# Weight buffers taken in the order they come free, the recurrence's filler products spread to its last reads, and an earlier context split at the end of each attention block

## What was changed

A unit now goes to the home whose tenant has the earliest last step (`homes`), and the waits, the loads and the laid-down split steps go by that. The recurrence's 116 products are spread over 34 steps in place of 32, so that some are left beside the reads behind the last inflow. In the last head of each block, the split of the previous head's context goes ahead of the exponents on ScalarE and ahead of the normalising on VectorE.

```diff
@@ -149,6 +149,19 @@
 UNIT_AT = {unit: n for n, unit in enumerate(UNITS)}
 
 
+def homes():
+
+    home, tenant = [], {}
+    for n, unit in enumerate(UNITS):
+        slot = n if n < RING else min(tenant, key=lambda i: (LAST_STEP[UNITS[tenant[i]]], tenant[i]))
+        home.append((slot, tenant.get(slot), 1 + sum(at == slot for at, *_ in home)))
+        tenant[slot] = n
+    return home
+
+
+HOMES = homes()
+
+
 def split_steps():
 
     first_high = {0: "recur", 1: "recur", 2: "wo", 3: "norm2", 4: "fk", 5: "fr"}
@@ -162,7 +175,7 @@
             continue
         step = max(step, first - 2, STEP_AT[("turn", 0)])
         if n >= RING:
-            free = LAST_STEP[UNITS[n - RING]] + 1
+            free = LAST_STEP[UNITS[HOMES[n][1]]] + 1
 
             late = STEPS[free][0][0] in ("head", "mlp") and STEPS[free - 1][0][0] != "turn"
             step = max(step, min(free + late, first - 1), free)
@@ -286,25 +299,29 @@
 
     def wait_raw(eng, n):
 
-        eng.wait_ge(raw_loaded[n % RING], 16 * (n // RING + 1 + SLOT_LOADS[n % RING]))
+        slot, _, times = HOMES[n]
+        eng.wait_ge(raw_loaded[slot], 16 * (times + SLOT_LOADS[slot]))
 
     def load_unit(sp, n):
-        if n >= RING:
-            wait_user(sp, UNITS[n - RING])
+        slot, tenant, _ = HOMES[n]
+        if tenant is not None:
+            wait_user(sp, UNITS[tenant])
         else:
-            for unit in [u for u, slot, _ in EARLY if slot == n][-2:]:
+            for unit in [u for u, at, _ in EARLY if at == slot][-2:]:
                 wait_user(sp, unit)
-        sp.dma_start(raw[n % RING][:, :], w_in[len(EARLY) + n]).then_inc(raw_loaded[n % RING], 16)
+        sp.dma_start(raw[slot][:, :], w_in[len(EARLY) + n]).then_inc(raw_loaded[slot], 16)
 
     def split_high(act, kind, number):
         for n in HIGH_AT.get((kind, number), ()):
             wait_raw(act, n)
-            nc.scalar.activation(w_high[n % RING][:, :], raw[n % RING][:, :], ACT.Copy).then_inc(w_hi, 1)
+            slot = HOMES[n][0]
+            nc.scalar.activation(w_high[slot][:, :], raw[slot][:, :], ACT.Copy).then_inc(w_hi, 1)
 
     def split_low(dve, kind, number):
         for n in LOW_AT.get((kind, number), ()):
             dve.wait_ge(w_hi, n + 1)
-            nc.vector.tensor_tensor(w_low[n % RING][:, :], raw[n % RING][:, :], w_high[n % RING][:, :].bitcast(F32),
+            slot = HOMES[n][0]
+            nc.vector.tensor_tensor(w_low[slot][:, :], raw[slot][:, :], w_high[slot][:, :].bitcast(F32),
                                     ALU.subtract).then_inc(w_lo, 1)
 
     def biased_low(dst, src, hi, bias, done):
@@ -359,7 +376,7 @@
         pe.wait_ge(w_lo, UNIT_AT[unit] + 1)
 
     def parts(unit):
-        return w[UNIT_AT[unit] % RING]
+        return w[HOMES[UNIT_AT[unit]][0]]
 
     def key(pe, u, half):
 
@@ -545,13 +562,16 @@
     AHEAD = 2
     OWN_LAG, MEAN_LAG, CENTER_LAG, VAR_LAG = 4, 7, 7, 11
 
-    RECUR_PRODUCTS = [C * (3 + 2 * len(RECUR_HEADS)) * p // NP for p in range(NP + 1)]
+    PRODUCTS = C * (3 + 2 * len(RECUR_HEADS))
+    RECUR_PRODUCTS = [min(PRODUCTS, PRODUCTS * p // (NP + 2)) for p in range(NP + READ_LAG + 1)]
 
     def recur_outs(u):
 
         ends = [(kind, head, C * n + C - 1) for n, (kind, head) in
                 enumerate([("g", 1), ("g", 2), ("g", 3)] + [(kind, head) for head in RECUR_HEADS for kind in "kv"])]
         low, high = (RECUR_PRODUCTS[2 * v] for v in (max(u - 1, 0), u))
+        if u == NU:
+            high = PRODUCTS
         return [(kind, head) for kind, head, end in ends if low <= end < high]
 
     def pair_of(t, p):
@@ -1035,9 +1055,8 @@
 
         pe.wait_ge(sel_loaded, 16 * 2)
         for p in range(NP + READ_LAG):
-            if p < NP:
-                for n in range(RECUR_PRODUCTS[p], RECUR_PRODUCTS[p + 1]):
-                    early_product(n)
+            for n in range(RECUR_PRODUCTS[p], RECUR_PRODUCTS[p + 1]):
+                early_product(n)
             if p >= READ_LAG and (p - READ_LAG) % 2:
                 c, q = divmod((p - READ_LAG) // 2, NJ)
                 if p == READ_LAG + 1:
@@ -1215,8 +1234,10 @@
             query_out(g)
             if g % H:
                 prob_out(g - 1)
+            if g % H == H - 1:
+                context_high(g - 1)
             exponent(g)
-            if g % H:
+            if 0 < g % H < H - 1:
                 context_high(g - 1)
             for u in heads_done("k", halves_made(g)):
                 s.key_out(act, u)
@@ -1310,8 +1331,10 @@
             if g % H:
                 s.split_low(dve, "head", g - 1)
             maximum(g)
+            if g % H == H - 1:
+                context_low(g - 1)
             normalise(g)
-            if g % H:
+            if 0 < g % H < H - 1:
                 context_low(g - 1)
             for u in heads_done("v", halves_made(g)):
                 s.value_out(dve, u)
```

## The program it belongs to

```python
# recurrent block, per sequence: 32 heads, a 16x16 state each
def step(s, rkvw):
    r_t, k_t, v_t, w_t = rkvw
    a = k_t[..., :, None] * v_t[..., None, :]
    out = jnp.einsum('bhi,bhij->bhj', r_t, u * a + s)
    return a + w_t[..., :, None] * s, out
...
x1 = x + og * g @ Wo.T
...
# two attention layers, 16 heads of 128 each; keys and values come from the same context
qh = (q_in @ wq + bq).reshape(b, q_len, H, K)
kh = (kv_in @ wk + bk).reshape(b, t, H, K)      # plus one bias key
vh = (kv_in @ wv + bv).reshape(b, t, H, K)      # plus one bias value
weights = softmax(einsum('bqhk,bthk->bhqt', qh, kh) / sqrt(K))
x = x + einsum('bhqt,bthk->bqhk', weights, vh).reshape(b, q_len, H * K) @ wo + bo
...
x = x + gelu(layer_norm(x) @ w_fc1 + b_fc1) @ w_fc2 + b_fc2
```

## The kernel as it stood

| what | value |
|---|---|
| time, median of 3 runs (lowest to highest) | 483.02 us (478.29 to 483.74) |
| the profiled execution: its time, span of its slowest core | 478.48 us, 476.6 us |
| TensorE: matmul busy, weight load busy | 436.3 us (92%), 375.3 us (79%) |
| VectorE, ScalarE busy | 290.2 us (61%), 207.9 us (44%) |
| chain of work that ended last | TensorE 67%, VectorE 18%, ScalarE 6% of the span |
| splitting a unit: high part on ScalarE, low part on VectorE | 1056 ns, 1219 ns, 60 times each |

### One profiled run, no edit

One profiled execution on the slowest core, in us unless ns is written; L12 is line 12 of the kernel. 1 busy time (PEld: TensorE's weight loads), 2 busy tenths in 40 slices (PEclk: granted clock), 3 DMA queues, 4 the chain that ended last, 5 costly groups with the idle time before them and its releaser, 6 DMA issues.

```text
span 476.5 us, 7352 instructions; the slowest of 8 cores (470.5 to 476.6 us)
## 1 busy us (share of the span) xinstructions
PE 436.3 (92%) x2770; PEld 375.3 (79%) x2770; DVE 290.2 (61%) x567; ACT 207.9 (44%) x501; POOL 19.1 (4%) x21
## 2 busy tenths in 40 slices
PE   7999999989986999999999998889979995889996
PEld 5867888756653688888999998868969995879996
DVE  3642286999995558165566666665654643366553
ACT  1613222211120527146565666465754643266661
POOL 0000000412220000000000000000000000000000
PEclk8998999999996999999999999999998998899999
DMA  7999546677691112212146308320191056304301
GB/s 195 339 317 304 165 138 167 173 201 216 209 246 70 45 44 67 67 54 79 46 128 198 118 4 277 127 81 1 49 304 47 1 177 201 109 1 135 130 1 44
DMA packets 20945, 62.87 MB, mean 132 GB/s; under 512 B 2352, under 2 KB 3504, under 8 KB 20912
## 3 DMA queue, kind: packets, MB, share of 16 engines
q1 hardware_dynamic: 20912, 62.42, 42.4%
HBM read 61.36 MB, written 1.05 MB: 131 GB/s over the span
## 4 chain that ended last, share of the span: by engine, by line
PE 67%; DVE 18%; ACT 6%; issue 4%; DMA 3%; SPq 0%; DVEq 0%; ACTq 0%
PE psum L1396 15%; PE psum L1342 12%; PE psum L907 11%; PE psum L406 3%; PE psum L1359 3%; PE psum L422 3%; DVE r_inflow L744 3%; DVE r_m L754 2%; DVE r_sx L754 2%; PE psum L1378 2%; PE psum L1368 2%; PE psum L391 2%; DMA r_v_rep<-v_home 2%; PE psum L375 2%; PE psum L916 2%
## 5 line engine op out<-in xcount | busy, mean ns | idle before, releaser
L307 DVE TENSOR_TENSOR w_lo<-raw,w_hi 128x1024 fp32r<-128x1024 f32 x60 | 72.5, 1219 | 4.8 <-ACT w_hi L302 3.2
L1396 PE MATMUL psum<-a_c_hi,w_hi 128*128 128x256 f32 x192 | 57.7, 300 | 7.2 <-DVE a_c_lo L311 4.6
L1342 PE MATMUL psum<-a_h_hi,w_hi 128*128 128x256 f32 x192 | 56.0, 292 | 8.5 <-DVE w_lo L307 6.6
L302 ACT ACTIVATE w_hi<-raw 128x1024 fp32r<-128x1024 f32 x60 | 62.0, 1056 | 0.0
L1396 PE MATMUL psum<-a_c_hi,w_lo 128*128 128x256 f32 x192 | 54.9, 286 | 0.0
L1396 PE MATMUL psum<-a_c_lo,w_hi 128*128 128x256 f32 x192 | 54.9, 286 | 0.0
L1342 PE MATMUL psum<-a_h_lo,w_hi 128*128 128x256 f32 x192 | 54.5, 284 | 0.0
L1342 PE MATMUL psum<-a_h_hi,w_lo 128*128 128x256 f32 x192 | 54.5, 284 | 0.0
L1168 ACT ACTIVATE a_prob<-psum,a_neg_max 128x128 f32<-128x128 f32 x64 | 22.9, 363 | 62.0 <-DVE a_neg_max L1250 62.0
L1396 PEld LDWEIGHTS psum<-a_c_hi,w_hi 128*128 128x128 f32 x192 | 37.4, 195 | 13.3 <-issue 13.3
L1342 PEld LDWEIGHTS psum<-a_h_hi,w_hi 128*128 128x128 f32 x192 | 36.7, 191 | 11.2 <-DVE w_lo L307 7.0
(11 more groups left out here) (177 smaller groups left out, 862.4 us busy)
## 6 DMA issues: line engine op xcount, KB each, us to landing
raw<-in_weights SPq DMA_DIRECT2D x78, 512.0 KB, 6.0
whole<-in_weights SPq DMA_DIRECT2D x18, 512.0 KB, 11.9
r_v_rep<-v_home SPq DMA_DIRECT2D x32, 256.0 KB
x<-in_x SPq DMA_DIRECT2D x1, 512.0 KB, 6.0
r_ctx<-in_ctx SPq DMA_DIRECT2D x1, 512.0 KB, 7.2
v_home<-r_gate SPq DMA_DIRECT2D x4, 128.0 KB
out<-x SPq DMA_DIRECT2D x2, 256.0 KB, 2.1
r_mix<-in_mix SPq DMA_DIRECT2D x1, 320.0 KB, 8.5
```

What stands on the lines that cost most here:

```text
L302: nc.scalar.activation(w_high[n % RING][:, :], raw[n % RING][:, :], ACT.Copy).then_inc(w_hi, 1)
L307: nc.vector.tensor_tensor(w_low[n % RING][:, :], raw[n % RING][:, :], w_high[n % RING][:, :].bitcast(F32), ALU.subtract).then_inc(w_lo, 1)
L1342: mm = nc.tensor.matmul(dst, wp[a][:, off + c * P:off + c * P + P], src[b][:, c, :], start=c == 0 and i == 0, stop=c == C - 1 and i == len ...
L1396: mm = nc.tensor.matmul(out_bank(c), wp[a][:, PIECE + c * P:PIECE + c * P + P], src[b][:, :], start=False, stop=last and c % 2 == 1 and i ...
```

## A guess before measuring

TensorE, 92% busy, was taken to bound the attention; 8.5 + 1 + 2 + 2 = 13.5 us, taken as 12 since some would return as other waits, gave 471 us, between 464 and 478 us 8 times in 10.

## Measured

New time over old: 0.9684, so faster.

| what | before | after |
|---|---|---|
| time, median of 4 runs each (lowest to highest) | 482.90 us (478.29 to 483.74) | 467.19 us (465.79 to 478.37) |
| ratio, 95% interval | | 0.9684 (0.9602 to 0.9766) |
| profiled execution: span of its slowest core | 476.6 us | 463.9 us |
| spans of the eight cores | 470.5 to 476.6 us | 458.9 to 463.9 us |

The kernel became 3.2% faster. Cores of a die at times run at a lower granted clock, which lengthens an execution (in the one of 478.37 us two cores stood at 0.926 and 0.929 in the mean): the ratio leaves that one out, and the experiments, where every kernel had such cores, are read by their ratios and by the stretches of the attention.

A forecast was written before the change was run, and what follows sets the result against it.

The forecast's parts named there:

- the two splits: Queries of heads 24 and 31: splits come a step sooner, the 6.6 us wait goes; worth about 8.5 us.
- the step on the recurrence: Recurrence: fewer products per step bring VectorE's awaited read forward 1.5 us; with the end gap, 2 us in the sum.
- The context split: Low-context waits, 4.6 us in three places, including the turns between the blocks and behind head 31: about 2 us go.
- The homes at the turn between the blocks: Three splits instead of five ahead of the last probabilities, three moved into head 14's step: about 1 us net.
- the seven products left for the end: End of recurrence: they shorten TensorE's 6.7 us idle gap but may not hold the clock; 0.5 to 1 us.
- The way to the other side: Head 14's packed splits and the moved context split delay scores and exponents; waits for probabilities cancel the gains: 485 us.

## Review

### Why the prediction was right, and where it was not

The forecast was 471 us (464 to 478); the kernel took 467.19 us in place of 482.90. The main step, the two splits, came as forecast; the step on the recurrence did not, and that the total came near is in part luck.

**The main cause: two splits of weights stood one step too late in the programs of ScalarE and VectorE.** In the kernel before, TensorE stood still ahead of the query of head 24 and of head 31 until VectorE had made the low part of that head's weights, 6.6 us in the two together, and then in most cases ran on at a low clock. The chain ahead of head 31's query, ScalarE, VectorE and TensorE in the kernel before (start us, us, engine, line, operation):

```profile
395.67 0.47 ACT L1182 ACTIVATE a_c_hi<-psum,cols 128x256 fp32r<-128x256 f32 x1
396.02 1.06 ACT L302 ACTIVATE w_hi<-raw 128x1024 fp32r<-128x1024 f32 x1
397.27 1.21 DVE L307 TENSOR_TENSOR w_lo<-raw,w_hi 128x1024 fp32r<-128x1024 f32 x1
398.54 0.39 PE L1342 MATMUL psum<-a_h_hi,w_hi 128*128 128x256 f32 x1 [3.21 <-DVE w_lo L307]
```

The high part starts right behind the context's, with no idle time ahead of it: ScalarE didn't wait for the load, which had landed 5.6 us ahead; it had only come to this instruction. The step was laid down before the program ran, from the last use of the home's tenant and one step of reserve. With the new homes alone the kernel took 488.32 us where the one before took 498.41 (ratio 0.979), and both waits were gone. With the new homes and the old split steps it took 497.52 us and both waits stayed, though the two units' data then lay there 17.2 and 24.1 us ahead of their splits. With the old homes and only these two splits moved one step forward it took 488.63 us (ratio 0.9839), and both waits were gone. So it is the place of the split that counts, not the arrival of the data; the new homes matter because the rule derives the place from them. The Trainium skill's page "Trainium Architecture — The Big Picture" (section Inside one NeuronCore) says that each engine runs its own instruction stream and meets the others only through semaphores; these runs agree, as a unit that had landed 24.1 us before was still waited for until ScalarE's and VectorE's programs came to it.

**The size of it came out, as the step was priced by its length and not by the wait; the figure itself had no working.** The forecast was 8.5 us for the two heads. The lines it went by, an output product at 346.67, 351.77 and 361.70 us, give steps of 5.10 and 9.93 us, so 4.83 us a step and 9.7 for two; for the 8.5 it gave no reason. The 9.93 is also 0.25 us too long, as the chain shows only the end of that last product, which began at 361.45. The steps from head 23's scores to head 25's and from 30's to 31's took 24.47 us together in the median of the eight cores before and 15.74 after: 8.7 us, of which the waits are 6.6. Most of the rest is the clock, and 0.3 us came back as a longer step of head 25 (5.10 to 5.39 us from the scores of head 24). The stretches just behind the two waits, and between them in the list the second wait itself, core 5 of the kernel before (columns: stretch, its length, busy us of TensorE, its weight loads, VectorE, ScalarE and GpSimd with instruction counts, granted clock, DMA):

```profile
358.40:361.70 3.30, 3.24 (x16) 3.25 (x17) 2.27 (x3) 0.91 (x2) 0.00 (x0) 0.54 0.07 26
395.30:398.50 3.20, 0.03 (x1) 0.00 (x0) 2.61 (x6) 1.78 (x6) 0.00 (x0) 1.00 0.25 56
398.50:402.40 3.90, 3.86 (x19) 3.86 (x20) 0.00 (x0) 0.81 (x2) 0.00 (x0) 0.56 0.93 311
```

TensorE stood for 3.2 us (0.03 us busy), and the 3.3 to 3.9 us behind the two waits ran at 0.54 and 0.56, that is for the most part at the lower of the two levels, 1.2 GHz; from 361.70 to 366.00 us it was at 1.00 again. The Trainium skill's page "TensorE: Matmul & The Clock Gate" (Part 1, What's actually happening) says that the throttled clock is the default and that activity releases it; the rows agree in that the full clock came back with work. Not every wait brought the clock down: behind the second one it stayed at 1.00 on three of the eight cores, and there the step took 8.14 to 8.15 us in place of 9.68. So of the 4.6 us that the step was longer on the slowest core, 3.0 are the wait and 1.5 the clock.

**The context split: right, about 2 us.** The forecast was that the earlier split takes about 2 us off the waits for a context's low part at the two turns. With the homes alone the turn between the blocks took 23.74 us at best and the turn behind the second block 11.02; in the full change 23.16 and 9.66. That is 0.6 and 1.4 us. On the cores whose clock fell behind the wait it is more: these turns took up to 25.28 and 12.51 us with the homes alone, and all eight cores of the full change took 23.17 and 9.67 at most. The two parts work together at the turn between the blocks: with the homes put back it took 24.57 us at best in place of 24.78, as the probabilities there stood behind five splits and were waited for 2.6 us in place of 1.5.

**The homes at the turn between the blocks: right.** The forecast gave about 1 us net; with the homes alone the turn went from 24.78 to 23.74 us, and the step of head 14, into which two splits moved beside the one that stood there (the forecast counted three moved), cost 0.3 us more (5.49 to 5.82 us between the scores of heads 14 and 15). The first block as a whole still took 0.2 us less (76.23 to 76.05 on the slowest cores).

**The recurrence: the step that failed.** The forecast took 1.5 us from VectorE's wait for a read, as fewer of the filler products would stand ahead of that read, and 0.5 to 1 us from the seven products left for the end, which would shorten TensorE's idle time there, whether or not its clock held. The wait lies at the first read, where only a few steps' products stand ahead of it: from the end of the small products that open this stage to the first read it took 9.25 us on every core at full clock of the kernels with the old spread and 8.82 with the new one, so 0.43 us, which is the 3.9 to 3.5 us of VectorE's wait. Behind it VectorE sets the pace (busy 10.00 of 10 us in each ten between 90 and 130 us, on the slowest cores before and after), and work that TensorE does later is mostly idle time moved: TensorE's waits for the reads were 11.1 us in all before (10.2 on one state buffer and, on the other, the 0.9 of the line below) and became 11.6.

```profile
PE psum L1049 <- DVE r_m L762: 0.9, 3, 0.4
```

On the slowest core the clock at the end fell all the same. The changed kernel's last reads and the products behind them:

```profile
145.00:150.00 5.00, 1.27 (x15) 0.42 (x17) 4.82 (x8) 2.58 (x4) 0.00 (x0) 0.98 0.38 142
150.00:153.00 3.00, 2.46 (x11) 1.33 (x12) 0.58 (x2) 0.00 (x0) 0.00 (x0) 0.50 0.00 0
153.00:156.20 3.20, 3.20 (x9) 2.08 (x8) 0.26 (x1) 0.42 (x1) 0.00 (x0) 0.50 0.00 0
```

and the same place in the kernel before:

```profile
150.50:153.00 2.50, 1.96 (x10) 0.99 (x11) 0.42 (x1) 0.00 (x0) 0.00 (x0) 0.50 0.00 0
153.30:156.80 3.50, 3.50 (x10) 2.31 (x9) 0.42 (x1) 0.43 (x2) 0.00 (x0) 0.52 0.00 0
```

The filler ran out ahead of the last reads in both: in the changed kernel TensorE was busy for 1.27 of the last 5 us of the recurrence, and what follows ran at 0.50 to 0.52 on both slowest cores. Other cores did better: of the cores that stood at 0.96 or more of the full clock through the recurrence, 14 with the new spread and 20 with the old one, the clock stayed at 1.00 behind the last read on 3 with the new spread and on none with the old one, and there the eight products of the next key took 1.89 us in place of up to 3.62. On these three the first head's scores came 64.4 us behind the last read, on all others 66.1 us or more. From the end of the small products to the first head's scores these cores took 144.3 to 147.7 us with the old spread (median 146.1) and 142.3 to 147.5 with the new one (median 145.6): about 0.5 us, less than the cores differ among themselves. So the recurrence gave some 0.4 to 0.5 us of a forecast 2. This part of the change was not run apart; what is firm is the 0.43 us at the first read.

**The sum.** On the profiled slowest cores, 8.7 us for the two heads, 1.6 for the turn between the blocks, 1.4 for the turn behind, 0.2 in the first block, 0.3 ahead of the first head's scores (217.79 to 217.47 us from the start) and 0.4 behind the last mean (62.28 to 61.84, where the changed kernel's cores themselves took 61.81 to 62.60, so that this is no gain of the change) are 12.6 of the 12.7 us between the spans. By the medians of the runs it is 15.7 us (482.90 to 467.19). The 3 us between the two are those by which the profiled executions lie under their medians: 4.4 us before (478.48 of 482.90) and 1.4 after (465.79 of 467.19). What made the other executions of the kernel before longer is not settled. A part may come from the spread of the cores: before, the four stretches that the change shortened took 59.91 to 63.69 us by core, as the clock fell behind some waits and not behind others, and the slowest core counts; after, they took the same on all eight within 0.1 us.

The forecast added its terms up to 13.5 us and took 12, as some of it would come back as other waits. What came back is small: 0.3 us in the step of head 14 and 0.3 in that of head 25. That 12 lies so near the 12.7 of the traces is luck in part: the 1.5 us taken off made up for a recurrence that was taken some 1.5 us too high.

**The way to the other side did not come about.** The forecast feared that the splits packed into head 14's step and the moved context split hold up scores and exponents, and that the gains come back as waits for probabilities. TensorE's waits for them, in the kernel before:

```profile
PE psum L1368 <- DVE a_prob L1261: 2.8, 4, 1.1
PE psum L1378 <- ACT a_p L1176: 1.5, 1, 1.5
```

and in the changed one:

```profile
PE psum L1391 <- DVE a_prob L1282: 2.9, 4, 1.1
PE psum L1401 <- ACT a_p L1195: 1.0, 1, 1.0
```

The first stayed as it was, and the second, at the turn between the blocks, became shorter.

### What to carry to other kernels

When work that prepares data stands at a fixed place in an engine's program, read whether the engine waited ahead of it or had only just come to it: in the second case an earlier load gives nothing (ratio 0.998 here), and moving the instruction one step forward gives the gain (0.984). Price a stall of TensorE by the length of the whole step beside an undisturbed one (9.68 against 5.10 us here, for a wait of 3.2; 8.14 where the clock held), not by the wait alone. Filler that is moved behind its place on an engine that does not set the pace mostly moves idle time (11.1 us of waits became 11.6 here).

### What the runs showed of the hardware beyond that

The same wait can cost differently on two cores. With the homes alone TensorE waited 2.5 us for the context's low part at the turn behind the second block; on one core the products behind it ran at the full clock, on another at little more than half of it, and that turn took 11.03 and 12.30 us. The stretches about the end of the wait (at 399.70 and 395.21 us), on those two cores, in the columns of the table of stretches above:

```profile
397.00:402.00 5.00, 2.45 (x21) 2.33 (x20) 2.71 (x7) 3.16 (x8) 0.00 (x0) 1.00 0.35 115
394.00:398.00 4.00, 2.79 (x13) 2.82 (x14) 2.22 (x5) 2.07 (x3) 0.00 (x0) 0.58 0.10 36
```

Both had been at 1.00 with 4.95 of 5 us busy in the head's step ahead of it. Why the clock fell on the one and not on the other stays open.
